# Sums over partitions three tiles later in TensorE's order, with the scale and split of a chunk at tiles 5, 7 and 9

### What is the reference?

```python
def _L0_attn_ref(x, w_gate, w_up, w_down):
    s = jax.nn.silu(jnp.einsum('bsh,ih->bsi', x, w_gate))
    k = int(0.5 * I)
    _, idx = jax.lax.top_k(-jnp.abs(s), k)
    flat = flat.at[rows, idx.reshape(B * S, k)].set(0.0)
    s = flat.reshape(B, S, I) * jnp.einsum('bsh,ih->bsi', x, w_up)
    return jnp.einsum('bsi,hi->bsh', s, w_down)

def _L0_ffn_ref(x, gate_Wq, up_Wq, down_Wq, ...):
    Wg, Wu, Wd = dequantize(...), dequantize(...), dequantize(...)
    h = jax.nn.silu(x @ Wg.T) * (x @ Wu.T)
    return h @ Wd.T

x = x + _layernorm(_L0_attn_ref(_layernorm(x), ...))
x = x + _layernorm(_L0_ffn_ref(_layernorm(x), ...))
```

### What does the change do?

The sum over partitions of the next chunk stands behind tile 4 of a chunk in place of tile 1, its scale at tile 5 (3 before), the high half at tile 7 (5), the low half at tile 9 (7) and the magnitude of the chunk after that at tile 15 (13 in the gate stage, 12 in the up stage). The last chunk but two of the up stage keeps the old places. The units of the down weights go in steps of 24 tiles in place of 26: magnitudes at 9 and 10 (6 and 7 before), sum at 15 (9), scale at 16 (10), splits at 17 and 25 (11 and 19). The issue of a chunk's load moves with the low half, by one in the order of SyncE.

```diff
--- before.py
+++ after.py
@@ -56,10 +56,13 @@
 UP_STEPS = ([k for k in range(3, 64) if k % 4 != 2][:NBITS], [k for k in range(58, 128) if k % 3 != 2][:NBITS])
 UP_MASKS = ((45, 49), (105, 109))
 
-UP_WD_MAGS = {26 * p + 6 + i: 2 * p + i for p in range(NPAIR) for i in range(2)}
-UP_WD_TOTAL = {26 * p + 9: p for p in range(NPAIR)}
-UP_WD_SCALE = {26 * p + 10: p for p in range(NPAIR)}
-UP_WD_SPLIT = {26 * p + 11 + 8 * i: 2 * p + i for p in range(NPAIR) for i in range(2)}
+UP_WD_MAGS = {24 * p + 9 + i: 2 * p + i for p in range(NPAIR) for i in range(2)}
+UP_WD_TOTAL = {24 * p + 15: p for p in range(NPAIR)}
+UP_WD_SCALE = {24 * p + 16: p for p in range(NPAIR)}
+UP_WD_SPLIT = {24 * p + 17 + 8 * i: 2 * p + i for p in range(NPAIR) for i in range(2)}
+
+TOTAL, SCALE, HIGH, LOW, READ = 4, 5, 7, 9, 15
+LAST_TOTAL, LAST_SCALE, LAST_HIGH, LAST_LOW = 1, 3, 5, 7
 UP_MASKED = {116: (0, 1), 117: (2, 3)}
 UP_SUMS = (117, 118, 119, 120)
 UP_SCALED = (119, 120, 121, 122)
@@ -368,7 +371,7 @@
                             unit_in(unit_after(n))
                         if n:
                             unit_out(n - 1)
-                    if e == 3:
+                    if e == 4:
                         chunk_in(c + 2)
 
             def s_row(tile, k):
@@ -433,7 +436,7 @@
                     sp.dma_start(w_slot(load)[:, 0:2 * BU_HALFS], wgu_dram[n - 4]).then_inc(w_full[load % 2], 16)
 
             for k in range(4 * NCH):
-                if k % 4 == 2 and k < 24:
+                if k % 4 == 3 and k < 20 or k == 22:
                     chunk_in(NCH + k // 4 + 2)
                 if k == 14:
                     for row in range(2):
@@ -659,11 +662,11 @@
                 for e in range(8):
                     for t in (2 * e, 2 * e + 1):
                         evacuate(4 * c + t // BT, t % BT)
-                    if e == 2:
+                    if 2 * e + 1 == HIGH:
                         chunk_high(c + 1)
                     if (c, e) in UNIT_AT and UNIT_AT[c, e]:
                         unit_high(UNIT_AT[c, e] - 1)
-                    if e == 6:
+                    if 2 * e + 1 == READ:
                         chunk_magnitude(c + 2)
 
 
@@ -681,9 +684,9 @@
                     down_magnitude(UP_WD_MAGS[k])
                 if k in UP_WD_SPLIT:
                     wd_high(UP_WD_SPLIT[k])
-                if c < 6 and t == 5:
+                if c < 6 and t == (HIGH if c < 5 else LAST_HIGH):
                     chunk_high(NCH + c + 1)
-                if c < 6 and t == 12:
+                if c < 6 and t == (READ if c < 4 else 13 if c < 5 else 12):
                     chunk_magnitude(NCH + c + 2)
                 if (c, t) == (5, 15):
                     chunk_high(2 * NCH - 1)
@@ -945,9 +948,9 @@
                             unit_low(n - 1)
                         else:
                             unit_scales()
-                    if e == 1:
+                    if 2 * e + 1 == SCALE:
                         chunk_scales(c + 1)
-                    if e == 3:
+                    if 2 * e + 1 == LOW:
                         chunk_low(c + 1)
             unit_low(N_UNITS - 1)
 
@@ -1045,9 +1048,9 @@
                     wd_scales(UP_WD_SCALE[k])
                 if k in UP_WD_SPLIT:
                     wd_low(UP_WD_SPLIT[k])
-                if c < 6 and t == 3:
+                if c < 6 and t == (SCALE if c < 5 else LAST_SCALE):
                     chunk_scales(NCH + c + 1)
-                if c < 6 and t == 7:
+                if c < 6 and t == (LOW if c < 5 else LAST_LOW):
                     chunk_low(NCH + c + 1)
                 if (c, t) == (5, 13):
                     chunk_scales(2 * NCH - 1)
@@ -1259,7 +1262,7 @@
             for k in range(NT, 2 * NCH * NT):
                 chunk_product(k // BT, k % BT)
                 c, t = divmod(k, NT)
-                if t == 1 and c < 2 * NCH - 2:
+                if c < 2 * NCH - 2 and t == (TOTAL if c < 2 * NCH - 3 else LAST_TOTAL):
                     chunk_total(c + 1)
                 if k - NCH * NT in UP_WD_TOTAL:
                     p = UP_WD_TOTAL[k - NCH * NT]
```

### Where does the old version spend its time?

The page is one execution under the profiler, slowest core; times in us unless marked ns, Lnnn a source line. Parts: engine busy times, 40 slices in busy tenths (PEclk is TensorE's granted clock), DMA queues, the critical chain, the costliest instruction groups (busy, mean ns, idle before and its releaser), DMA issues.

```text
span 2903.9 us, 45463 instructions
## 1 busy us (share of the span) xinstructions
PE 2824.3 (97%) x19848; PEld 1958.7 (67%) x19848; DVE 2015.6 (69%) x2767; ACT 1282.6 (44%) x1306; POOL 291.2 (10%) x297
## 2 busy tenths in 40 slices
PE   7999999899889999999999999999999999999998
PEld 5666666566556787446898544898744589854477
DVE  7577787888789686887987698888689794221102
ACT  6333344784684453455454536626355542011100
POOL 1000000335335400000000000000000000000000
PEclk9999999999999999999999999999999999999999
DMA  5666666645545524323352433243424234222222
GB/s 198 198 237 228 253 249 222 246 157 198 195 157 205 210 95 187 132 111 112 135 190 112 181 126 127 102 170 135 194 87 155 109 123 165 84 107 111 93 115 99
DMA packets 83112, 458.05 MB, mean 158 GB/s; under 512 B 6881, under 2 KB 29665, under 8 KB 57057
## 3 DMA queue, kind: packets, MB, share of 16 engines
q1 hardware_dynamic: 66016, 393.27, 37.2%
q0 software_dynamic: 16896, 61.87, 5.5%
HBM read 347.11 MB, written 108.00 MB: 157 GB/s over the span
## 4 chain that ended last, share of the span: by engine, by line
PE 87%; DVE 5%; DMA 3%; ACT 3%; issue 2%; POOL 0%; SPq 0%; ACTq 0%; DVEq 0%; POOLq 0%
PE psum L1199 84%; PE psum L1189 2%; DMA rows<-in_wg_a 1%; ACT y_rows L620 1%; DVE search_rows L962 1%; DMA search_rows<-s_dram 1%; DMA wgu_dram<-weights 1%; ACT y_rows L578 1%; DVE weights L839 1%; DVE rows L908 0%; DVE search_rows L1004 0%; DVE rows L900 0%; ACT rows L599 0%; ACT y_rows L572 0%; ACT rows L606 0%
## 5 line engine op out<-in xcount | busy, mean ns | idle before, releaser
L1199 PE MATMUL psum<-weights,transposed 128*128 128x256 f16 (+2 forms) x14592 | 1842.4, 289 | 4.9 <-ACT y_rows L614 4.9
L1199 PEld LDWEIGHTS psum<-weights,transposed 128*128 128x128 f16 (+1 forms) x14592 | 1431.4, 98 | 403.1 <-ACT y_rows L614 5.2
L1199 PE MATMUL psum<-transposed,weights 128*128 128x512 f16 (+1 forms) x4608 | 916.3, 362 | 9.7 <-issue 9.7
L1199 PEld LDWEIGHTS psum<-transposed,weights 128*128 128x128 f16 x4608 | 450.9, 98 | 472.4 <-issue 10.3
L620 ACT ACTIVATE junk<-search_rows,candidates 128x2752 uint8<-128x2752 f32 x192 | 496.0, 2584 | 226.7 <-DVE candidates L972 189.3
L962 DVE TENSOR_SCALAR_CACHE_REDUCE junk<-search_rows,candidates 128x2752 uint8<-128x2752 f32 x186 | 572.2, 3077 | 4.3
L1113 DVE SCALAR_TENSOR_TENSOR y_rows<-psum,hb_scales,y_rows 128x512 f32<-128x512 f32 x88 | 66.0, 750 | 308.6 <-PE psum L1199 308.4
L614 ACT ACTIVATE y_rows<-psum,unscales 128x344 f32<-128x344 f32 x256 | 135.4, 540 | 282.2 <-PE psum L1199 278.9
L508 POOL TENSOR_TENSOR rstd<-mean_var,minus_half 128x1 f32<-128x1 f32 x64 | 35.3, 552 | 1837.2 <-DVE mean_var L811 1837.2
L533 POOL TENSOR_TENSOR y_rows<-y_rows,weights 128x344 f32<-128x344 f32 x128 | 181.1, 1426 | 270.7 <-ACT y_rows L614 244.8
L620 ACT ACTIVATE y_rows<-search_rows,candidates 128x2752 uint8<-128x2752 f32 x64 | 165.4, 2584 | 65.1 <-DVE candidates L972 49.0
(11 more groups left out here) (116 smaller groups left out, 1459.6 us busy)
## 6 DMA issues: line engine op xcount, KB each, us to landing
weights<-wgu_dram SPq DMA_DIRECT2D x44, 2048.0 KB, 7.8
weights<-wda_dram SPq DMA_DIRECT2D x16, 2816.0 KB, 10.8
weights<-wdb_dram SPq DMA_DIRECT2D x16, 2816.0 KB, 9.5
s_dram<-y_rows POOLq DMA_DIRECT2D x32, 688.0 KB, 8.3
search_rows<-s_dram SPq DMA_DIRECT2D x16, 1376.0 KB, 8.2
weights<-s_dram SPq DMA_DIRECT2D x32, 688.0 KB, 4.7
su_dram<-y_rows POOLq DMA_DIRECT2D x32, 688.0 KB, 6.4
rows<-su_dram SPq DMA_DIRECT2D x16, 1376.0 KB, 12.0
```

The source lines that it names most:

```text
L1199: last = nc.tensor.matmul(PS[:, 4 + bank, at:at + width], lhs(hx, hw, kb, m), rhs(hx, hw, kb, m), start=n == 0, stop=n == 3 * blocks - 1)
```

### How long did it take before?

| what | value |
|---|---|
| time, median of 3 runs | 2907.92 us (2907.32 to 2908.55) |
| profiled execution, its own time | 2905.76 us |
| its span | 2903.9 us |
| TensorE matmul busy | 2824.3 us, 97% |
| VectorE busy | 2015.6 us, 69% |
| ScalarE busy | 1282.6 us, 44% |
| first sum over partitions starts | 9.5 us into the span |
| TensorE busy from 541 to 640 us | 93.33 of 99.00 us |
| VectorE and ScalarE busy from 733 to 839 us | 89.43 and 84.91 of 106.00 us |

### Did it help?

The kernel needs nearly the same time, 0.31% less.

The changed kernel takes 2900.5 us as a median of ten runs (2893.7 to 2906.3), the kernel before 2908.3 us beside it. The ratio is 0.9969 with a 95% interval of 0.9956 to 0.9981: 7.8 us faster.

The account below looks back on a forecast made before the run. TensorE was taken to bound both stages, losing time at sums over partitions. Gains of 7 us (first two down sums), 2.6 (gate stage) and 4 (of 13.3 us) made about 14 us, so 2894 us; range 2880 to 2907 us.

Parts of the forecast that it names:

- the term of the gate stage: Gate stage, waits of TensorE at chunk sums: 2.6 us gained (19.5 - 9.5 - 7.4).
- those of the up stage: Up stage, down sums: 7 us kept of the first two sums' 14.4, and 4 of the other 13.3 us.
- The waits at the sums are the most that can come back: Both stages: TensorE's removable waits are 27.7 us at down sums plus 10.0 at chunk sums, at most 37.7 us.
- Half of the first two down sums' 14.4 us is kept: Up stage: nine tenths of 14.4 us leaves TensorE, but only half is kept through the search chain, 7 us.
- Of the third sum's 12.1 us some comes back: Up stage: tile 55 evacuated earlier, second pair of search rows asked for earlier; 4 of 13.3 us gained.
- The last sum keeps its place and its wait: Up stage's end: the 7.4 us wait stays, ending a ScalarE and VectorE chain from the search rows' load to 865 us.
- The strongest way to the other side: Up stage: search rows land 12.9 us later behind down weights' transfers, taking all gains, about 2912 us; slower had chance 0.10.

### Why the prediction had the direction right and the gain too large

The change makes the kernel 7.8 us faster (ratio 0.9969, 0.9956 to 0.9981), and the main cause is the gate stage: with the new places of the chunk sums, scales and splits in the gate stage alone, and the up stage as before, the kernel gained 6.7 us (0.9977, 0.9967 to 0.9987). What went there is a wait of TensorE for one sum over partitions, and the slow clock behind it. The moves of the up stage, to which the forecast gave 11 of its 14 us, are worth about 1 to 2 us together (7.8 - 6.7 = 1.1 us by the medians), which can't be told from nothing; there VectorE and ScalarE set the time. The forecast of 2894 us and its range of 2880 to 2907 us hold the 2900.5 us, and that is in part luck: the term of the gate stage was too small (2.6 us) and those of the up stage far too large (11 us).

- *The waits at the sums are the most that can come back, 37.7 us, and 2.6 us of it in the gate stage.* The waits were read rightly: 27.7 us at the four down sums became none. But a wait's price was taken to be its length. Behind the gate stage's wait of 2.55 us the granted clock stood at 0.50 for 6 us, and the 384 products after it took 59.10 us where they take 56.16 without the wait. So this sum cost 2.55 + 2.94 = 5.5 us (3.7 and 5.9 us in two more traces with the old places, nothing in five with the new ones), and the term of 2.6 us was about half of what it should have been. That is the term that carries the result. The wait came from a load that landed 19.92 us after it was asked for; the sum three tiles later stands behind its landing.

- *Half of the first two down sums' 14.4 us is kept, 7 us.* This step failed. With only the four tables of the down weights changed, all waits at the down sums went, and the kernel was 6.8 us slower (1.0024, 1.0013 to 1.0034). The waits had become waits for a free bank, 35.3 us over the whole kernel in place of 4.9. TensorE runs further ahead until its four banks are full, but VectorE and ScalarE need as long as before for the search steps, the splits and the magnitudes between them. When each search step of the up stage counted only half of the columns, on top of the whole change, the stage up to its last sum took 342.2 us in place of 368.1, and the kernel 2872.0 us: most of the lag needs the search at its full length.

- *Of the third sum's 12.1 us some comes back because tile 55 is evacuated sooner.* The mechanism was right and belongs to the chunk places alone: with those, and the down tables as before, the second pair of search rows was asked for at 709.7 us in place of 721.5 (6.3 of the 11.8 us are the earlier start of the stage), and this wait went without the sum being moved. What was wrong is that it would stay gained. In the changed kernel TensorE starts chunk 13 at 786.4 us (its stretches of products counted at 3.50 us a tile), 23.4 us ahead of the kernel before (809.8), and goes on behind the last sum only 14.7 us ahead (853.9 against 868.6).

- *The last sum keeps its place and its wait, which ends a chain of ScalarE and VectorE from the landing of the search rows on.* The chain was misread: in the kernel before it runs over TensorE's own products from 745 to 828 us, and over ScalarE and VectorE only behind that. And the wait grew from 7.4 to 10.2 us. In both kernels 22.4 us pass from the start of the low half of chunk 14 to the last chunk's sum (845.77 to 868.16 us before, 831.07 to 853.47 us after), a chain of search steps, splits and magnitudes on VectorE and ScalarE that TensorE can't shorten. It arrives earlier and stands longer. With this sum and its scale two tiles later, on top of the change, the wait fell to 1.5 us and the kernel took 2891.9 us (0.9944, 0.9931 to 0.9957): the give-back at this place was real time, not time that would have been lost elsewhere.

- *The strongest way to the other side: the rows land 12.9 us later behind the down weights' transfers, 2912 us.* With only the down tables changed this happened: the rows landed 7.6 us later, behind a store, a load of down weights and a load of a chunk (the first row 18.4 us after it was asked for, in place of 12.9), and that kernel took 2915.9 us. The 2912 us does not follow from the forecast's own terms, as 2894 + 12.9 is 2907. In the whole change the store and the load of down weights stand ahead of the rows too, but the chunk's load goes out behind them, and the first row lands in 10.3 us. So the two parts of the change don't add up: down tables alone +6.8 us, chunk places alone -9.2 us (0.9970), both -7.8 us (0.9969).

What stays open: the runs of the changed kernel spread over 12.6 us. The traces show waits for a bank in the gate stage of 0 to 5 us each that differ between executions and come from stores that ScalarE waits for; that they make up the spread was not shown, and no run moved them.

### What carries over to other kernels?

Before a wait on the busiest engine is priced, ask what the engine that ended it was doing. If that engine lags because it has nearly as much work as the stage has time, moving the wait only moves where the busiest engine stops, from a sum to a full bank or to the next fixed place, and the last fixed place collects what was saved. If it only stood for a transfer and has time to spare (ScalarE was busy for 155 of 411 us of the gate stage), a few tiles more remove the wait for good, and with it the slow clock behind it, which here cost as much again. Where steps are moved in program order, look at what the mover sends ahead of a transfer that another engine waits for: one part of the change removed the wait of 12.1 us, and the other part alone turned it into one of 13.0 us at a bank.

### What did the hardware show that was not expected?

Waits this short had a price in clock, and it did not go by their length. In the kernel before, 2.55 us of waiting in the gate stage was followed by 6 us at a granted clock of 0.50, and the wait of 4.89 us in chunk 3 as well: 144 products took 24.04 us in place of 21.16. Behind the wait of 12.09 us at the third down sum 96 products took 15.91 us in place of 14.16, so the longest wait cost less in clock than the shortest of the three. In the changed kernel's trace a wait of 2.32 us in chunk 3 cost nothing beyond itself (216 products in 31.67 us, at a granted clock of 1.00), while with the gate stage alone changed one of 4.13 us there was followed by 216 products in 33.22 us.
